# Where the hop operands and the adjacency buffers lie in SBUF, modulo 2 KB

## What was changed

The diff moves the declarations of `u` (with the four tensors that lie on it) up, right behind `mt`, and adds an unused tensor `half_row` in front of the adjacency buffers. Nothing else differs: same instructions, same sizes.

```diff
         mt = sb("mt", [P, NT, N], BF16)
+        with nc.sbuf_tensor("u", [P, 2, NT, W], F32R) as u:
+            u_hi, u_lo = u[:, 0], u[:, 1]
+
+        wt = sb("wt", [P, NW, N])
+        x1_t = sb("x1_t", [P, 2, NT, D])
+        g1 = sb("g1", [P, NT, GE])
+        scaled = sb("scaled", [P, NT, D])
+        sb("half_row", [P, W // 2 - 32])
         a_raw = sb("a_raw", [P, Q, KQ * P])
         a_hi = sb("a_hi", [P, Q, KQ, P], F32R)
         a_lo = sb("a_lo", [P, Q, KQ, P], F32R)
...
         rden = sb("rden", [P, NT])
-        with nc.sbuf_tensor("u", [P, 2, NT, W], F32R) as u:
-            u_hi, u_lo = u[:, 0], u[:, 1]
-
-        wt = sb("wt", [P, NW, N])
-        x1_t = sb("x1_t", [P, 2, NT, D])
-        g1 = sb("g1", [P, NT, GE])
-        scaled = sb("scaled", [P, NT, D])
```

## The program it belongs to

```python
# layer 0: two hops through the adjacency for every batch
h = relu(layernorm(x))
x1 = einsum('bnf,nw->bwf', h, adj)
x2 = 2 * einsum('bnf,nw->bwf', x1, adj) - h
x = x + relu(concat([h, x1, x2, x1, x2]) @ Theta1 + bias)
# layer 1: attention masked by the adjacency
h = einsum('bnf,fo->bno', relu(layernorm(x)), w)
e = leaky_relu(e_src[:, :, None] + e_dst[:, None, :], 0.2)
alpha = softmax(where(adj > 0, e, -inf), axis=-1)
x = x + einsum('bij,bjo->bio', alpha, h)
```

## Where the time went without the edit

| what | value |
|---|---|
| time, median of 3 runs | 1349.03 us (1348.01 to 1349.55) |
| the profiled execution: time / span | 1348.83 us / 1347.1 us |
| granted TensorE clock, mean | 0.997 of full speed |
| TensorE matmul busy | 1319.7 us, 98% of the span |
| TensorE weight load busy | 1182.5 us, 88% |
| VectorE / ScalarE / GpSimd busy | 60% / 31% / 6% |
| TensorE idle that another engine ended | 16.2 + 1.4 + 1.2 + 0.9 + 0.6 us |

### One profiled run, no edit

The page is one execution under the profiler, slowest core; times in us unless marked ns, Lnnn a source line. Parts: engine busy times, 40 slices in busy tenths (PEclk is TensorE's granted clock), DMA queues, the critical chain, the costliest instruction groups (busy, mean ns, idle before and its releaser), DMA issues. The chain is left out here.

```text
span 1347.1 us, 24699 instructions
## 1 busy us (share of the span) xinstructions
PE 1319.7 (98%) x8453; PEld 1182.5 (88%) x8453; DVE 809.8 (60%) x1584; ACT 419.9 (31%) x882; POOL 86.5 (6%) x156
## 2 busy tenths in 40 slices
PE   5999999999999999999999999999999999999997
PEld 5988888888888888888877888899999999999997
DVE  5743343555555554334456666687777778777774
ACT  6922222355455542222244454312010111101011
POOL 1310000011111110000000000010000000000000
PEclk9999999999999999999999999999999999999999
DMA  5553433565555535343587877540321303123001
GB/s 170 188 188 117 122 119 119 154 196 175 186 192 188 179 123 168 117 123 118 180 191 200 219 205 206 159 152 2 124 95 32 126 0 125 43 82 120 5 32 32
DMA packets 262810, 177.61 MB, mean 132 GB/s; under 512 B 43952, under 2 KB 243536, under 8 KB 261744
## 3 DMA queue, kind: packets, MB, share of 16 engines
q1 hardware_dynamic: 250496, 135.89, 35.5%
q0 software_dynamic: 12272, 41.18, 8.3%
HBM read 126.42 MB, written 42.22 MB: 125 GB/s over the span
## 5 line engine op out<-in xcount | busy, mean ns | idle before, releaser
L977 PE MATMUL ps<-g,wt 128*128 128x129 f32 (+1 forms) x4096 | 461.9, 276 | 0.0
L977 PEld LDWEIGHTS ps<-g,wt 128*128 128x128 f32 x4096 | 460.2, 192 | 1.6 <-issue 0.2
L622 DVE TENSOR_TENSOR a_lo<-a_raw,a_hi 128x512 fp32r<-128x512 f32 x256 | 176.4, 690 | 280.2 <-ACT a_hi L456 279.9
L456 ACT ACTIVATE a_hi<-a_raw 128x512 fp32r<-128x512 f32 x256 | 160.6, 630 | 424.0 <-PE ps L964 409.7
L962 PE MATMUL ps<-u,a_hi 128*128 128x512 f32 x512 | 209.0, 408 | 0.0
L964 PE MATMUL ps<-u,a_lo 128*128 128x512 f32 x512 | 202.5, 395 | 0.0
L963 PE MATMUL ps<-u,a_hi 128*128 128x512 f32 x512 | 201.6, 394 | 0.0
L962 PE MATMUL ps<-z,a_hi 128*128 128x512 f32 x512 | 199.5, 390 | 0.0
L964 PE MATMUL ps<-z,a_lo 128*128 128x512 f32 x512 | 199.2, 389 | 0.0
L963 PE MATMUL ps<-z,a_hi 128*128 128x512 f32 x512 | 199.2, 389 | 0.0
L726 DVE SCALAR_TENSOR_TENSOR wt<-a_raw,rq,mt 128x2048 f32<-128x2048 f32 x64 | 149.4, 2350 | 41.3 <-PE ps L977 41.3
(11 more groups left out here) (77 smaller groups left out, 741.5 us busy)
## 6 DMA issues: line engine op xcount, KB each, us to landing
a_raw<-in_adj SPq DMA_DIRECT2D x256, 256.0 KB, 2.7
xt<-in_x SPq DMA_DIRECT2D x64, 256.0 KB, 3.8
z_scratch<-z_st POOLq DMA_DIRECT2D x64, 256.0 KB, 2.7
zin<-z_scratch SPq DMA_DIRECT2D x64, 256.0 KB, 2.9
g_scratch<-g_st POOLq DMA_DIRECT2D x32, 260.0 KB, 2.4
g<-g_scratch SPq DMA_DIRECT2D x8, 1040.0 KB, 7.6
x_scratch<-xt POOLq DMA_DIRECT2D x32, 256.0 KB, 3.6
x_t<-x_scratch SPq DMA_DIRECT2D x8, 1024.0 KB, 5.0
```

The costliest lines, as they stand in the source:

```text
L456: nc.scalar.activation(a_hi[:, q].rearrange("p k c -> p (k c)"), a_raw[:, q, :], ACT.Copy).then_inc(hi_ready, 1)
L622: nc.vector.tensor_tensor(a_lo[:, q].rearrange("p k c -> p (k c)"), a_raw[:, q, :], a_hi[:, q].rearrange("p k c -> p (k c)").bitcast(F32), ...
L977: last = nc.tensor.matmul(ps[:, t // PER, col:col + GC], wt[:, u, P * t:P * (t + 1)], g[e][:, jj * NW + u, 0:GC], start=opens, stop=True, ...
```

## On the chip

The kernel needs nearly the same time, 0.45% less.

The kernel with the change takes 1342.53 us in the median of 5 runs (1342.27 to 1342.94), the kernel before 1348.49 us in the runs beside it (1347.97 to 1349.55). The ratio is 0.9955 with a 95% interval of 0.9942 to 0.9967: 6.0 us faster, 4.5 to 7.8 us by the interval. The profiled execution took 1342.43 us with a span of 1340.7 us.

What follows compares the result with a forecast made beforehand. TensorE, busy 98% of the span, was taken to bound the kernel where the change acts. 1,536 second-hop matmuls x 6.7 ns = 10.2 us less gave 1349.0 - 10.2 = 1338.8 us, range 1334 to 1351.

Steps and rivals of the forecast that it cites:

- The prediction's other cause for a slow `u`: Second hop: `u` is slow from VectorE's writes, say, not its offset; time stays near 1349 us; chance of the same 0.18.
- The half row does nothing: Adjacency buffers: blocks already begin 0, 512, 1,024 and 1,536 bytes past z's offset; 1,024 bytes only exchanges these places, no gain.
- the way to slower that the prediction named: First hop: half row puts z at 233.3 ns, u gains nothing; ends near 1359 us; chance of slower 0.16.

## Looking back

### Why the prediction was right in direction and too large in size

The main cause is shown: before, `u` lay 160 bytes (modulo 512) from the adjacency blocks that TensorE loads as weights; with the change it agrees with them, and in a dense stream its matmuls go from 233.3 to 226.7 ns. With 160 bytes of padding in front of `u` and nothing else the kernel took 1342.74 us, as with the change; with the adjacency moved to `u`'s offset instead, `u` was quick and `z` slow (234.3 ns), at 1353.81 us. There `z` was as slow in the steps during which no other engine and no DMA packet was at work, which leaves TensorE's own two reads.

- *TensorE bounds the hops, so what a matmul costs counts in full, and its idle time of about 20 us lies nearly all before the hops.* Right in the main: TensorE is busy for 98% of the span before and after, and the phases of the second hop became shorter by 3.22 and 3.86 us while all others kept their lengths. But the idle time was misread. 15.4 us of it lie before the first hop and 4.8 us behind its start, 2.7 us of these in the second hop of the second half, where TensorE waits three times for `h` from ScalarE. These waits grew with the change (below).
- *The offset of `u` makes it slower than `z`, and with `z`'s offset it goes at `z`'s rate.* Right for the dense stream. The prediction spoke of the adjacency's offset modulo 2 KB. The runs narrow this to a distance between block and row modulo 512 bytes: 0 and 1,024 bytes are quick, 128 and 160 are slow. Whether a smaller step, such as 256 bytes, would do was not tried. The prediction's other cause for a slow `u`, what VectorE writes in the second hop, falls with the 160 bytes of padding, which changed nothing in that work.
- *The half row does nothing.* Right as it was argued, with a caution. A distance of a whole row gave 1342.85 us, and half a row added to the kernel before gave 1348.98 us beside 1348.85, with `z` still at 226.7 ns, so the way to slower that the prediction named did not occur. But without the `half_row` line the adjacency lands 128 bytes off and the kernel takes 1356.93 us. So the padding is needed to reach a multiple of 512 bytes; whether it makes half a row or a whole one does not matter.
- *Layer 1 keeps its rate.* Right: 445 and 446 matmuls in the same 50 us windows, and 463.83 us for the phase where it had 463.79.
- *VectorE and ScalarE feed the first hop without TensorE waiting, so they should feed the second.* Not everywhere: three waits for ScalarE's `h` took 2.74 us before and 3.46 us with the change, so 0.7 us of what the matmuls saved was waited away.
- *1,536 matmuls x 6.7 ns = 10.2 us, all on the path.* This is the step that was mis-sized: the trace shows 7.1 us, the medians 6.0. The 6.7 ns were read from a dense stretch of 30 matmuls and multiplied by all of the second hop. But the second hop is broken by transposes and projections into stretches of 12, 24, 36, 48 and 84 matmuls. In those of 12, which follow the transposes of `h`, a quick pair does not run at its quick rate at once, and three of the other stretches end in the waits for `h`.

By the starts in the two traces, from the first matmul of a stretch to whatever TensorE starts next:

| stretch, matmuls | stretches | before, us | after, us | saved | at 6.7 ns each |
|---|---|---|---|---|---|
| 12 | 45 | 129.84 | 128.09 | 1.75 | 3.6 |
| 24 | 15 | 85.34 | 83.13 | 2.21 | 2.4 |
| 36 | 14 | 120.76 | 117.97 | 2.79 | 3.4 |
| 48 and 84 | 2 | 32.11 | 31.47 | 0.64 | 0.9 |
| all | | | | 7.39 | 10.2 |

What is missing in the stretches of 36 and of 48 and 84 is mostly the waits. These are the first transposes after the three stretches that end in one, with the idle time before them in brackets; before:

```profile
694.05 0.66 PE L922 MATMUL ps<-ident,h 128*128 128x128 f32 x4 [1.05 <-ACT h L470]
708.05 0.66 PE L922 MATMUL ps<-ident,h 128*128 128x128 f32 x4 [1.24 <-ACT h L470]
721.27 0.66 PE L922 MATMUL ps<-ident,h 128*128 128x128 f32 x4 [0.46 <-ACT h L470]
```

and with the change:

```profile
690.75 0.65 PE L923 MATMUL ps<-ident,h 128*128 128x128 f32 x4 [1.28 <-ACT h L471]
704.68 0.66 PE L923 MATMUL ps<-ident,h 128*128 128x128 f32 x4 [1.48 <-ACT h L471]
717.83 0.66 PE L923 MATMUL ps<-ident,h 128*128 128x128 f32 x4 [0.70 <-ACT h L471]
```

Two of these stretches, of 36 matmuls, took 9.88 and 9.11 us before and 9.88 and 9.10 us with the change: what their matmuls saved went into the wait. The third, of 84, saved 0.34 of 0.56 us. The 12 stretches of 36 that end in no wait went from 8.48 to 8.25 us each, 0.23 us less, nearly the full 36 x 6.7 ns = 0.24 us.

Two thirds of what is missing in the table lies in the stretches of 12. One of them in the timeline of the kernel before, from the transposes ahead of it to the projections behind it; of the hop matmuls every third is shown:

```profile
257.67 0.60 PE L922 MATMUL ps<-ident,h 128*128 128x128 f32 x4
258.02 0.48 PE L962 MATMUL ps<-u,a_hi 128*128 128x512 f32 x1
...
258.81 0.39 PE L962 MATMUL ps<-u,a_hi 128*128 128x512 f32 x1
...
259.51 0.39 PE L962 MATMUL ps<-u,a_hi 128*128 128x512 f32 x1
...
260.21 0.39 PE L962 MATMUL ps<-u,a_hi 128*128 128x512 f32 x1
...
260.91 1.28 PE L933 MATMUL ps<-t_cat,ht 128*128 128x128 f32 x10
```

The same stretch with the change:

```profile
257.61 0.60 PE L923 MATMUL ps<-ident,h 128*128 128x128 f32 x4
257.97 0.48 PE L963 MATMUL ps<-u,a_hi 128*128 128x512 f32 x1
...
258.75 0.40 PE L963 MATMUL ps<-u,a_hi 128*128 128x512 f32 x1
...
259.44 0.40 PE L963 MATMUL ps<-u,a_hi 128*128 128x512 f32 x1
...
260.14 0.39 PE L963 MATMUL ps<-u,a_hi 128*128 128x512 f32 x1
...
260.82 1.39 PE L934 MATMUL ps<-t_cat,ht 128*128 128x128 f32 x11
```

Before, the groups of three take 0.79, 0.70, 0.70 and 0.70 us. With the change they take 0.78, 0.69, 0.70 and 0.68: only the last is at the quick rate, and the stretch saves 0.04 us where 12 x 6.7 ns are 0.08. Over all 45 of these stretches the second to the tenth matmul save 3.1 ns each. Not every break does this: in the stretches of 36, which follow the projections with `w_ext`, the same places save 6.9 ns, and `u` is at 227 ns from its second step. Nor is it `u` as such: in the stretch of 84, which follows the dense stream on `z` directly, it is at its quick rate from the first. Why a quick pair needs some matmuls to reach its pace after the transposes is not settled.

So of the 3.1 us between 10.2 and 7.1, 1.9 are missing in the stretches of 12, 0.7 went into the three waits, and 0.3 into the work between the stretches, which took that much more (7.39 to 7.1); the small rest is spread over the other stretches. Outside the hops the trace has 0.2 us more before the first hop and 0.4 us more after the last matmul of layer 1, so that the two profiled executions differ by 6.4 us. The step from there to 6.0 us in the medians lies within the interval of the medians, 4.5 to 7.8 us.

### What to carry to other kernels

Where one TensorE operation runs at two rates at the same shape and clock, look at the addresses of its two operands: here it was enough to put the moving rows at a multiple of 512 bytes from the weight blocks, with 160 bytes of padding. After any edit of the declarations in front of either operand, work the distance out again: 128 bytes off in both hops cost 14.4 us against the change (1356.93 to 1342.53). And size a gain per instruction by the stretches in which it will act: one that was read in a dense stream was worth about half in stretches of 12 after transposes, and nothing in two stretches of 36 that ended in a wait for another engine. Look for such waits inside the phase that is to become shorter, and not in a total over the span.

### What the runs showed of the hardware

The rate of these fp32r matmuls depends on the distance between their two operands, both of which a matmul only reads. In the dense streams of all seven placements, at a mean granted clock of 0.997 or 0.998, by the starts in the traces, a matmul took 226.7 ns at distances of 0 and 1,024 bytes, 232.4 ns at 128 bytes, and 233.4 and 234.3 ns at 160 bytes one way and the other. The Trainium skill, in "SBUF — State Buffer", section "A bandwidth-pool intuition that's wrong (but worth ruling out)", gives TensorE a second, independent read port for the weights, beside that of the moving operand. The traces do not agree that the two reads are independent in time: changing the adjacency's offset alone took `z` from 226.7 to 234.3 ns, also in the steps in which no other engine and no DMA packet was at work. What the two reads meet in was not shown. Within a chunk the blocks lie 512 bytes apart, and before the change the three matmuls on `z` for a block take 680 ns at each of the four places; distances other than these, 256 bytes among them, were not tried.
